# Value projections 512 columns wide over two weight chunks, no filler matmuls over x, and new instruction lists

**Profiler page.** One profiled execution on the slowest core, in us unless ns is written; L12 is line 12 of the kernel. 1 busy time (PEld: TensorE's weight loads), 2 busy tenths in 40 slices (PEclk: granted clock), 3 DMA queues, 4 the chain that ended last, 5 costly groups with the idle time before them and its releaser, 6 DMA issues.

```text
span 151.8 us, 3260 instructions; the slowest of 8 cores (150.9 to 152.0 us)
## 1 busy us (share of the span) xinstructions
PE 145.5 (96%) x1188; PEld 104.1 (69%) x1188; DVE 107.5 (71%) x285; ACT 98.6 (65%) x189; POOL 88.7 (58%) x87
## 2 busy tenths in 40 slices
PE   6998999999999999999999999999999999999981
PEld 4886887576857667873777679884768596586440
DVE  1864798169799874998895877589786524953743
ACT  3397768985794898698455976597688799050000
POOL 7347000000399699207996797099999999995330
PEclk9999999999999999999999999999999999999998
DMA  4998100000000000000010012002000031104202
GB/s 144 178 284 284 51 0 6 2 0 0 4 0 0 4 0 0 4 0 1 24 51 4 1 43 33 0 18 52 8 0 0 5 70 40 36 1 71 69 2 69
DMA packets 5371, 5.93 MB, mean 39 GB/s; under 512 B 2412, under 2 KB 3436, under 8 KB 5356
## 3 DMA queue, kind: packets, MB, share of 16 engines
q1 hardware_dynamic: 5068, 5.47, 14.2%
q10 hardware_dynamic: 288, 0.26, 0.5%
HBM read 5.41 MB, written 0.29 MB: 38 GB/s over the span
## 4 chain that ended last, share of the span: by engine, by line
PE 61%; POOL 24%; DMA 6%; issue 3%; DVE 2%; SPq 2%; ACT 1%; POOLq 0%; DVEq 0%; ACTq 0%
POOL acc L458 16%; PE pair L610 16%; PE z_ps L626 11%; PE pair L585 7%; DMA early<-wqkv 6%; POOL acc L452 5%; PE pair L481 4%; PE pair L648 4%; PE pair L486 3%; PE pair L490 3%; PE pair L572 2%; PE pair L550 2%; POOL early L466 2%; PE pair L551 2%; PE pair L552 2%
## 5 line engine op out<-in xcount | busy, mean ns | idle before, releaser
L458 POOL TENSOR_TENSOR acc<-acc,prob 128x768 f32<-128x768 f32 (+5 forms) x44 | 52.5, 1193 | 6.1 <-DVE prob L915 1.1
L765 ACT ACTIVATE prob<-pair 128x896 f32<-128x896 f32 (+4 forms) x48 | 37.2, 812 | 14.7 <-PE pair L610 14.1
L626 PE MATMUL z_ps<-prob,vals 128*64 128x256 f32 (+7 forms) x240 | 32.5, 406 | 0.0
L626 PEld LDWEIGHTS z_ps<-prob,vals 128*64 128x64 f32 x240 | 15.2, 136 | 15.1 <-issue 10.2
L451 POOL COPY acc<-prob 128x128 f32<-128x128 f32 x8 | 2.3, 290 | 39.4 <-DVE prob L915 30.6
L897 DVE TENSOR_REDUCE part_max<-pair 128x2 f32<-128x1024 f32 x16 | 19.4, 1223 | 6.7 <-PE pair L585 6.4
L915 DVE SCALAR_TENSOR_TENSOR prob<-prob,seen_ps 128x128 f32<-128x128 f32 (+1 forms) x56 | 15.4, 298 | 10.2 <-ACT prob L765 10.2
L890 DVE CUSTOM_DVE_ANT_0 pair<-pair,consts_sb,part_max 128x256 f32<-128x256 f32 (+1 forms) x32 | 18.4, 623 | 4.4 <-PE pair L585 4.4
L686 ACT ACTIVATE less_max<-turned 4x128 fp32r<-4x128 f32 x64 | 19.6, 306 | 1.8 <-DVE turned L970 1.0
L610 PE MATMUL pair<-q_hi,k_hi 64*128 64x448 f32 (+7 forms) x128 | 20.5, 313 | 0.0
L610 PE MATMUL pair<-q_hi,k_lo 64*128 64x448 f32 (+7 forms) x128 | 20.4, 311 | 0.0
(11 more groups left out here) (103 smaller groups left out, 254.0 us busy)
## 6 DMA issues: line engine op xcount, KB each, us to landing
tokens<-recip_rows SPq DMA_DIRECT2D x14, 128.0 KB, 3.1
early<-wqkv SPq DMA_DIRECT2D x3, 384.0 KB, 9.2
wo_sb<-wo SPq DMA_DIRECT2D x1, 512.0 KB, 8.2
tokens<-x ACTq DMA_DIRECT2D x2, 128.0 KB, 3.0
tokens<-x SPq DMA_DIRECT2D x2, 128.0 KB, 2.8
early<-w SPq DMA_DIRECT2D x1, 256.0 KB, 5.7
early<-wqkv SPq DMA_DIRECT2D x1, 256.0 KB, 6.4
w_sb<-w SPq DMA_DIRECT2D x1, 256.0 KB, 8.6
```

What stands on the lines that cost most here:

```text
L458: nc.gpsimd.tensor_tensor(a[:, :, q0:OWN], a[:, :, q0:OWN], prob[:, slot % RING, :, col:col + queries_of(j)], ALU.add)\
L626: last = mm(bank[lo_half(h), q0 % bank_queries(p):q0 % bank_queries(p) + q1 - q0], vals[(p // 2) % 2][:, j, (p % 2) * P + h * DH:(p % 2) * ...
L765: nc.scalar.activation(prob[:, slot % RING, :, 0:width], pair_of(e)[:, :, 0:width], ACT.Exp)\
```

**Starting point.**

| what | value |
|---|---|
| time, median of 3 runs | 153.78 us (153.38 to 154.61) |
| the profiled execution's own time | 153.85 us |
| its span | 151.8 us on the page's core, 150.9 to 152.0 us over the cores |
| PE busy | 145.5 us (96%) |
| weight loads of PE | 104.1 us (69%) |
| DVE busy | 107.5 us (71%) |
| ACT busy | 98.6 us (65%) |
| POOL busy | 88.7 us (58%) |
| granted TensorE clock over the cores | 0.994 to 1.0 |

**Reference program.**

```python
xn = _layernorm(x, axis=-1)
k = einsum('ihd,bpd->biph', W_K, xn)
q = einsum('ihd,bpd->biph', W_Q, xn)
v = einsum('ihd,bpd->biph', W_V, xn)
scores = einsum('biph,biqh->biqp', k, q)
scores_masked = tril(scores) - 1e10 * (1.0 - mask)
attn = softmax(scores_masked / sqrt(64), axis=-1)
z = einsum('biph,biqp->biqh', v, attn)
s = einsum('df,bqf->bqd', W_O, z_flat)
h = relu(xn @ W1 + b1)
g = silu(h @ W2 + b2)
out = x + s * g
```

**Change tried.**

- A value projection (V) covers one tile of 128 tokens and two chunks of the weights, as three matmuls of 512 columns, where it covered two tiles and one chunk, as six matmuls of 256 columns. There are 16 of them, as before. Three homes of 256 columns take the place of two for the values.
- The filler matmuls over x (F, five entries of two matmuls each) are gone. The first two matmuls of K.0.0 are an entry of their own (KH), which needs only the first half of x.
- The lists of all engines are new: one entry (W1.1) lies between Q.0 and the first product for the maxima (B.0.0), where three did (W1.3, W1.2, V.0.2); the projections of later pairs, the scores, PV, L and Z stand in other places.
- The reciprocals' DMAs have a semaphore for each of the two buffers, and their list is interleaved otherwise.

```diff
 ORDER "pe":
-        "D.0 D.1 X.0 D.2 D.3 D.4 F.0 X.1 F.1 F.2 K.0.0 Q.0 W1.3 W1.2 V.0.2 B.0.0 B.0.1 W1.0 K.0.1 W1.1 K.2.1 K.1.1 V.1.3",
-        "B.0.2 B.0.3 F.3 K.1.0 V.0.1 Q.2 V.0.0 B.0.4 B.0.5 F.4 V.0.3 Q.1 W2 V.1.1 B.1.0 S.0.0 S.0.1 B.1.1 K.2.0 V.1.0",
...
-        "B.5.0 S.3.4 S.3.5 B.5.1 L.1 L.2 K.6.1 K.6.0 Q.6 V.2.1 B.5.2 B.5.3 PV.3.1 PV.3.2 PV.3.3 B.5.4 S.4.0 S.4.1 S.4.2",
-        "B.5.5 PV.3.4 PV.3.5 S.4.3 B.6.0 S.4.4 S.4.5 B.6.1 V.3.1 Q.7 K.7.0 V.3.2 K.7.1 V.2.3 V.3.0 V.2.0 V.3.3 B.6.2",
-        "B.6.3 PV.4.0 PV.4.1 B.6.4 B.6.5 S.5.0 PV.4.2 L.3 B.7.0 S.5.1 S.5.2 S.5.3 S.5.4 B.7.1 S.5.5 L.4 B.7.2 B.7.3",
...
+        "D.0 X.0 D.1 D.2 D.3 D.4 X.1 KH K.0.0 Q.0 W1.1 B.0.0 B.0.1 W1.3 K.1.1 K.0.1 W1.0 V.0.2 B.0.2 B.0.3 K.2.0 W1.2",
+        "V.0.0 B.0.4 B.0.5 K.2.1 K.1.0 Q.1 Q.2 W2 B.1.0 S.0.0 S.0.1 B.1.1 V.0.5 V.0.6 B.1.2 S.0.2 S.0.3 S.0.4 B.1.3",
...
+        "S.3.5 B.5.1 PV.2.4 PV.2.5 B.5.2 B.5.3 Q.6 K.5.1 V.1.4 V.1.6 K.6.0 V.1.3 K.6.1 V.1.1 V.1.5 B.5.4 S.4.0 S.4.1",
+        "S.4.2 B.5.5 PV.3.0 S.4.3 B.6.0 S.4.4 B.6.1 PV.3.1 PV.3.2 B.6.2 B.6.3 S.4.5 PV.3.3 PV.3.4 PV.3.5 B.6.4 S.5.0",
+        "B.6.5 K.7.1 Q.7 K.7.0 V.1.2 V.1.7 L.3 L.4 B.7.0 S.5.1 S.5.2 S.5.3 S.5.4 S.5.5 B.7.1 PV.4.0 PV.4.1 PV.4.2",
...
 ORDER "dve", around the masks of pair 4:
-        "M.3.4 B.5.4 M.3.5 B.5.5 B.6.0 B.6.1 Q.7 M.4.0 M.4.1 M.4.2 M.4.3 RR.2 T.5 K.7.0 M.4.4 K.7.1 M.4.5 B.6.2 B.6.3",
+        "K.6.0 K.6.1 M.3.4 M.3.5 B.5.4 B.5.5 M.4.0 RR.1 M.4.1 M.4.2 B.6.0 B.6.1 M.4.3 T.5 B.6.2 B.6.3 M.4.4 B.6.4",
...
-        vals = [sb(f"vals{i}", [P, TILES, CHUNK]) for i in (0, 1)]
+        vals = sb("vals", [P, 3, TILES, CHUNK])
+        HOME = [0, 1, 0, 2]
...
-            def project(e, r, col, hi, lo, blocks):
+            def project_hi(e, r, col, hi):
                 claim(e)
-                out = bank_of(e)
                 cols = slice(col, col + P)
-                mm(out[:, :], w_hi[:, r, cols], hi, start=True, stop=False)
+                mm(bank_of(e)[:, :], w_hi[:, r, cols], hi, start=True, stop=False)
...
+                if e[0] == "KH":
+                    pe.wait_ge(first_hi, 1)
+                    pe.wait_ge(x_hi, 1)
+                    project_hi(("K", 0, 0), 0, 0, xh[:, 0:BANK])
...
                 if e[0] == "V":
                     _, r, i = e
-                    pe.wait_ge(w_lo_done[r], 1)
+                    for chunk in (2 * r, 2 * r + 1):
+                        pe.wait_ge(w_lo_done[chunk], 1)
                     if r == 0:
-                        pe.wait_ge(*freed(("X", i // 2)))
+                        pe.wait_ge(*freed(("X", 2 * i // TILES)))
                     claim(e)
-                    out = bank_of(e)
-                    for k in (0, 1):
-                        tok = slice((2 * i + k) * P, (2 * i + k + 1) * P)
-                        dst = out[:, k * CHUNK:(k + 1) * CHUNK]
-                        mm(dst, xh[:, tok], w_hi[:, r, VALUES], start=True, stop=False)
-                        mm(dst, xh[:, tok], w_lo[:, r, VALUES], start=False, stop=False)
-                        last = mm(dst, xl[:, tok], w_hi[:, r, VALUES], start=False, stop=True)
-                    last.then_inc(proj_full, 1)
+                    out = bank_of(e)[:, :].rearrange("p (k f) -> p k f", k=2)
+                    tok, both = slice(i * P, (i + 1) * P), slice(2 * r, 2 * r + 2)
+                    mm(out, xh[:, tok], w_hi[:, both, VALUES], start=True, stop=False)
+                    mm(out, xh[:, tok], w_lo[:, both, VALUES], start=False, stop=False)
+                    mm(out, xl[:, tok], w_hi[:, both, VALUES], start=False, stop=True).then_inc(proj_full, 1)
```

More of the change, by code:

```diff
@@ L46 @@
     "pe": [
[12 rows of a table removed]
[12 rows of a table added]
     ],
     "act": [
[7 rows of a table removed]
[7 rows of a table added]
     ],
     "dve": [
[9 rows of a table removed]
[9 rows of a table added]
     ],
     "pool": [
[3 rows of a table removed]
[3 rows of a table added]
     ],
     "sp": [
-        "RA.0 RB.0 RC.0 RA.1 RB.1 RC.1 RA.2 RB.2 RC.2 RA.3 RB.3 RC.3 RA.4 RB.4 RC.4 RA.5 RB.5 RC.5 RA.6 RB.6 RC.6",
+        "RA.0 RB.0 RA.1 RC.0 RB.1 RA.2 RC.1 RA.3 RB.2 RB.3 RC.2 RA.4 RC.3 RB.4 RC.4 RA.5 RA.6 RB.5 RC.5 RB.6 RC.6",
     ],
@@ L146, in attention_gated_by_ffn @@
     entry, free_pairs, in_pair, before = {}, [0, 1, 2], {}, {}
-    for at, e in enumerate(order_pe):
+    banked = [("K", 0, 0) if e[0] == "KH" else e for e in order_pe]
+    for at, e in enumerate(banked):
         if e in entry or (e[0] not in ("X", "K", "Q", "V", "W1", "W2", "L", "S", "B", "O") and e != ("PV", PAIRS - 1, 0)):
@@ L150, in attention_gated_by_ffn @@
         members = [e]
-        if e in halves and order_pe[at + 1] in halves:
-            members = [e, order_pe[at + 1]]
+        if e in halves and banked[at + 1] in halves:
+            members = [e, banked[at + 1]]
         if e[0] in ("O", "PV"):
@@ L169, in attention_gated_by_ffn @@
         if e[0] in ("K", "Q", "V"):
-            first_of.setdefault(("w", e[1] if e[0] == "V" else e[1] // 2), e)
+            for chunk in ((2 * e[1], 2 * e[1] + 1) if e[0] == "V" else (e[1] // 2,)):
+                first_of.setdefault(("w", chunk), e)
         if e[0] == "K":
@@ L298, in attention_gated_by_ffn @@
         summing = sem("summing")
-        r_out = sem("r_out")
+        r_out = [sem(f"r_out{i}") for i in (0, 1)]
         r_in = [sem(f"r_in{i}") for i in (0, 1)]
-        sums_in = sem("sums_in")
+        sums_in = [sem(f"sums_in{i}") for i in (0, 1)]
         recip_done = sem("recip_done")
@@ L382, in _ @@
                     sp.wait_ge(sums_free, p + 1)
-                    sp.dma_start(recip[p % 2][:, :], sums_wide[p % 2][0:P:32, :]).then_inc(sums_in, 16)
+                    sp.dma_start(recip[p % 2][:, :], sums_wide[p % 2][0:P:32, :])\
+                      .then_inc(sums_in[p % 2], 16)
                 if e[0] == "RB":
@@ L386, in _ @@
                     sp.wait_ge(recip_done, p + 1)
+                    if p >= 2:
+                        sp.wait_ge(r_in[p % 2], 32 * (p // 2))
                     sp.dma_start(recip_rows[p % 2].rearrange("h (m c) -> (h m) c", m=P // 2), recip[p % 2][:, :])\
-                      .then_inc(r_out, 16)
+                      .then_inc(r_out[p % 2], 16)
                 if e[0] == "RC":
                     p = e[1]
-                    sp.wait_ge(r_out, 16 * (p + 1))
+                    sp.wait_ge(r_out[p % 2], 16 * (p // 2 + 1))
                     if p < 2:
@@ L485, in project @@
                     pe.wait_ge(w_lo_done[r], 1)
-                mm(out[:, :], w_lo[:, r, cols], hi, start=False, stop=False)
+                mm(bank_of(e)[:, :], w_lo[:, r, cols], hi, start=False, stop=False)
+            def project(e, r, col, hi, lo, blocks):
+                if e != ("K", 0, 0):
+                    project_hi(e, r, col, hi)
+                out = bank_of(e)
+                cols = slice(col, col + P)
                 if e[1] == 0:
@@ L621, in _ @@
                     for j, col in SLOTS[s][0]:
-                        if p % 2 == 0 and j % 2 == 0:
-                            pe.wait_ge(*freed(("V", p // 2, j // 2)))
+                        if p % 4 == 0:
+                            pe.wait_ge(*freed(("V", p // 4, j)))
                         for bank, q0, q1, through in sums_of(p, j):
@@ L626, in _ @@
                                 last = mm(bank[lo_half(h), q0 % bank_queries(p):q0 % bank_queries(p) + q1 - q0],
-                                          vals[(p // 2) % 2][:, j, (p % 2) * P + h * DH:(p % 2) * P + (h + 1) * DH],
+                                          vals[:, HOME[p // 2], j, (p % 2) * P + h * DH:(p % 2) * P + (h + 1) * DH],
                                           prob[:, (p * NS + s) % RING, h, col + q0 - STEP * j:col + q1 - STEP * j],
@@ L737, in _ @@
                     act.wait_ge(proj_full, use[e] + 1)
-                    copy(vals[r % 2][:, 2 * i:2 * i + 2, :],
+                    copy(vals[:, 0:3:2, i, :] if r else vals[:, 0:2, i, :],
                          bank_of(e)[:, :].rearrange("p (k f) -> p k f", k=2)).then_inc(free_of(e), 1)
@@ L783, in _ @@
                     if p > 1:
-                        act.wait_ge(sums_in, 16 * (p - 1))
+                        act.wait_ge(sums_in[p % 2], 16 * (p // 2))
                     copy(sums_wide[p % 2][:, :], bank_of(("L", p))[:, 0:HALF]).then_inc(sums_free, 1)
@@ L917, in _ @@
                     last.then_inc(masked, 1)
[L918 to L928, removed]
                 if e[0] == "RR":
                     p = e[1]
-                    dve.wait_ge(sums_in, 16 * (p + 1))
+                    dve.wait_ge(sums_in[p % 2], 16 * (p // 2 + 1))
                     nc.vector.reciprocal(recip[p % 2][:, :], recip[p % 2][:, :]).then_inc(recip_done, 1)
```

**Effect.** Run time went down by 1.1%.

The changed kernel takes 151.74 us (median of 4 runs, 151.56 to 153.29). The kernel before took 153.78 us. The ratio is 0.9888, with a 95% interval of 0.9842 to 0.9935: faster by 1.1%, between 0.7% and 1.6%. The profiled execution took 151.75 us. All times here are medians over executions without a die at a lower granted clock; with one, the kernel before took 173.0 us at 0.82 to 0.88 on four cores.

A forecast was written before the change was run, and what follows sets the result against it. PE was taken to bound the kernel where the change acts. Savings of 0.4 us (width), 0.7 and 0.2 us (fillers) and 0.6 us (POOL's earlier start) summed to 1.9 us, giving 151.9 us, range 149.8 to 154.3 us.

The forecast's parts named there:

- The width of the value projections: On PE, 48 value matmuls of 512 columns replace 96 of 256, about 11.0 against 11.4 us: 0.4 us saved.
- The fillers: On PE, dropping the two late fillers saves 0.34 us each, together 0.7 us; replacing the four at 9.89 us saves 0.2 us.
- POOL's earlier start on pair 4: At the seam to the later half, new lists start POOL's sums one or two microseconds sooner; 0.6 us counted for the end.
- The way to a slower kernel: Value projections await both weight chunks' split, later entries await banks: PE waits of 0.5 us each, 155 us; slower chance 0.15.

**Why the prediction was right, and where its steps failed.**

The forecast was 151.9 us, and the kernel took 151.74 us, against 153.78 us before. The direction and size were right. That the number is so close is luck: one step of the sum failed, one was too large, one part of the gain was missing, and these errors cancelled.

**The main cause of the gain** is twofold. First, the order of the end, in the lists of DVE and of SP's DMAs: with that order alone put into the kernel before, it took 153.02 us, a ratio of 0.9951, and PE's stretch from the last pair's first product with the values to its last entry fell from 13.63 to 12.56 us, as in the change. Second, PE does less up to there, and the new lists leave no wait that swallows this: from the transposes of x to the last pair PE takes 123.77 us, against 124.74 us, 1.0 us less. Both parts are needed. Wide value projections, no fillers and the new end on the old lists, with the first value projection moved behind its weights' split, left that stretch at 124.82 us, with two new waits of 0.51 and 0.38 us for DVE. Undone alone in the changed kernel, the width cost 0.44 us and the fillers 0.35 us of it. What is left for the order alone is 0.2 us by subtraction, which is no more than the cores differ by, and the parts need not add up: with the end alone put back the changed kernel took 158.00 us, and the old lists with wide projections, no fillers and the first value projection in its old place took 157.77 us.

**The width of the value projections**, forecast at 0.4 us by the intervals of 0.12 us for 256 columns and 0.23 us for 512: right. With 256 columns put back alone PE took 0.44 us more for the stretch up to the last pair. The Trainium skill, in "TensorE: Matmul & The Clock Gate", section "Wait — 56ns, not 53.3ns?", gives the start-to-start time as the columns over 2.4 GHz plus about 2.5 ns, which for 512 columns is 215.7 ns. The traces have 0.23 us here, and the measured pace decides. By the page's rule the 96 and the 48 matmuls would differ by 0.12 us, an estimate from the page's figures.

**The fillers**, forecast at 0.7 us for the two late entries and 0.2 us for the first: too large where the forecast looked for them. Put back alone the two late ones delay PE by 0.16 us each, though each holds it for 0.34 us, and the first ones by nothing. The step took what a filler occupies for what it delays: half of its time lies in waits that PE has there, behind the products for the row maxima, without it too. Taken out of the kernel before alone they gain nothing: it took 154.97 us, a ratio of 1.0054, with a wait of 0.36 us for DVE in the place of one of them. The whole kernel with the fillers back is nearer the forecast: the span of the median core is 150.1 us over nine executions, against 149.4 us. The part beyond the 0.35 us isn't explained; POOL's last scaling starts 1.4 us later there, and on two cores PE waits 0.66 and 0.40 us for it.

**POOL's earlier start on pair 4**, forecast at one or two microseconds of lead and 0.6 us of gain: this step failed. The lead is 6.5 us (92.44 against 98.95 us), but it's spent before the end: POOL starts on pair 7 at 130.36 us, where it was 130.94 us. In neither kernel does PE wait for POOL ahead of the end, on any core, so a lead had no such wait to shorten; the gain came from the order of the end, which the sum didn't have. No run moves POOL's start alone, so how much of the 1.0 us ahead of the end needs it stays open.

**The end** was missing from the sum. In the old trace PE waits 0.5 to 0.65 us for DVE ahead of its last entry on seven cores and 0.72 us for POOL on the slowest one, and a fetch of the sums on SP is issued 3.7 us after ACT has them ready. That shows in the timelines of SP and DVE; the page of the profile, with PE at 96% busy, hides it.

**The way to a slower kernel**, that value projections wait for both chunks' split and later entries for banks, was a true danger. On the old lists it cost 1.3 us ahead of the first value projection. The new list puts that projection later, behind one of the feed-forward network: on core 0 POOL ends the split at 15.89 us and the projection starts at 16.25 us, without a wait, but with only 0.4 us to spare.

Left open: which entries of the new lists in the front and the middle take the waits away. The run that moved two projections ahead of the first products for the maxima, in PE's list alone, made PE wait 2.98 us for DVE, whose list had not been changed, and took 157.05 us; it measured that wait and the clock behind it.

**What to carry to other kernels.**

A filler, or any work that is taken off a full engine, is worth what it delays and not what it occupies: look at what ends the time behind it, and expect nothing where another engine's result does. In a chain of small steps over several in-order queues (a DMA list, a vector list), look at how long each step's data had been ready before it was issued; one unrelated long step in one of the lists can set the end. When the lists of several engines are tuned together, moving two entries in one list can cost more than the whole tuning gained (here 157.05 against 151.74 us, where the tuning had gained 2.0 us), so test a part by undoing it in all lists.

**What the runs showed of the hardware.**

- PE idle for 2.98 us after work that had held it full came with a granted clock of 0.50, or 1.2 GHz, on all eight cores: on core 0 matmuls of 512 columns started 0.43 us apart instead of 0.23 us until 22.8 us, where the idle stretch had ended at 17.16 us. The Trainium skill, "TensorE: Matmul & The Clock Gate", section "What's actually happening", says that the clock is gated to 1.2 GHz when the engine has been idle, and activity releases it; the trace agrees. PE came 4.3 us late to the last pair, of which 3.0 us are the wait.
- DVE's product of gate and sig (128x512, both operands in SBUF) took 0.69 us on all cores of the kernel before and 1.76 us on core 0 of the change, where it started at 138.19 us, just behind POOL's scaling, 138.13 to 139.40 us. The two lines, from the timelines of POOL and DVE:

```profile
138.13 1.27 POOL L472 TENSOR_TENSOR early<-early,tokens 128x512 f32<-128x512 f32 x1 [1.96 <-DMA tokens<-recip_rows]
```

```profile
138.19 1.76 DVE L982 TENSOR_TENSOR gate<-gate,sig 128x512 f32<-128x512 f32 x1
```

  By the Trainium skill, "SBUF — State Buffer", section "SBUF: two separate sides", a DVE instruction with two SBUF inputs and a GpSimd instruction that reads SBUF exclude each other for the whole instruction, and the one that starts first goes through. The trace agrees: 139.95 us, where the product ends, less 0.69 us is 139.26 us, near the end of POOL's. It holds the other way round too: on core 7 of the change the product starts first, at 138.06 us, and takes 0.69 us, and POOL's scaling, which starts at 138.12 us, takes 1.75 us instead of 1.27 us.
- A store of 4 KB of reciprocals to HBM landed in 1.4 to 1.6 us in all 56 cases on the eight cores of the kernel before. In the change the store for pair 6 took 2.3 to 4.0 us, on the old lists with wide projections and no fillers that for pair 5 took 3.0 to 3.4 us, and in the change with the fillers back both took 2.4 to 3.2 us. Nothing in the profile says why, and it lengthens the chain to POOL's last scaling: with the fillers back that scaling starts on core 0 at 143.8 us, against 141.7 us in the change.
